# Two PSUM bank rotations made continuous, and a block's transposes split in two through another bank

## The edit

The bank of a pair is its number in the whole program modulo 3, so that every bank is reused three pairs later without exception. The transposes of a new block now both go through `l1_bank`: the first half behind pair 14 of the block's second tile, once layer 1's sum has read that bank, the second half behind pair 0 of the third tile, once ScalarE has copied the first half out. ScalarE's copies move too: the first behind its pair 15 of the second tile, the second behind its pair 0 (and the copy into `x_bank`) of the third tile. Layer 1 still waits for both copies before its first matmul into the bank, behind pair 1. The wait of a_bank 2 for a copy is left only in the first tile.

```diff
-        def bank(par, at, banks):
-
-            n = PAIRS * par + at
-            return n % banks, next(d for d in range(1, 2 * PAIRS) if (n - d) % (2 * PAIRS) % banks == n % banks)
+        def bank(t, at, banks):
+
+            return (PAIRS * t + at) % banks
...
-            def turn_out(b):
+            def turn_out(b, half, turn):
 
                 wait(act, x_rows_out, 128 * b)
-                for half, turn in enumerate(turn_banks):
-                    act.wait_ge(turned, 2 * b + half + 1)
-                    nc.scalar.activation(x_t[:, half * DG:(half + 1) * DG, :].rearrange("p g b -> p (g b)"),
-                                         turn, ACT.Copy).then_inc(turned_out, 1)
+                act.wait_ge(turned, 2 * b + half + 1)
+                nc.scalar.activation(x_t[:, half * DG:(half + 1) * DG, :].rearrange("p g b -> p (g b)"),
+                                     turn, ACT.Copy).then_inc(turned_out, 1)
...
+                    if t % TPB == 1 and at == PAIRS - 1 and t + TPB < T:
+                        turn_out(t // TPB + 1, 0, l1_bank[:, :])
+                    if t % TPB == 2 and at == 0 and t + TPB < T:
+                        turn_out(t // TPB + 1, 1, l1_bank[:, :])
...
-            over_tiles(act, pair_of_tiles, turn_out)
+            over_tiles(act, pair_of_tiles, lambda b: None)
...
-            def transposes(b):
-
-                pe.wait_ge(gathered, 16 * F * (b + 1))
-                starts = isinstance(b, int) and b == 0
-                for half, turn in enumerate(turn_banks):
-                    if half == 0 and not starts:
-
-                        pe.wait_ge(a_scaled, PAIRS * (TPB * (b - 1) + 2) - 2)
-                    if half == 1 and not starts:
-
-                        pe.wait_ge(sum1_added, TPB * (b - 1) + 3)
-                    for k in range(4):
...
+            def transposes(b, half, turn):
+
+                for k in range(4):
...
-                    which, before = bank(par, at, A_BANKS)
-                    wait(pe, a_scaled, PAIRS * t + at + 1 - before)
-                    if par == 0 and at == 2:
-                        pe.wait_ge(turned_out, 2 * b_turned + 1)
-                    group(a_bank[which], j, 2 * HG * g, par).then_inc(a_done, 1)
-                    which, before = bank(par, at, D_BANKS)
-                    wait(pe, d_added, PAIRS * t + at + 1 - before)
-                    group(d_bank[which], j, 2 * HG * g + HG, par).then_inc(d_done, 1)
+                    wait(pe, a_scaled, PAIRS * t + at + 1 - A_BANKS)
+                    if t == 0 and at == 2:
+                        pe.wait_ge(turned_out, 1)
+                    group(a_bank[bank(t, at, A_BANKS)], j, 2 * HG * g, par).then_inc(a_done, 1)
+                    wait(pe, d_added, PAIRS * t + at + 1 - D_BANKS)
+                    group(d_bank[bank(t, at, D_BANKS)], j, 2 * HG * g + HG, par).then_inc(d_done, 1)
+                    if t % TPB == 1 and at == PAIRS - 2 and t + TPB < T:
+                        pe.wait_ge(gathered, 16 * F * (t // TPB + 2))
+                        pe.wait_ge(sum1_added, t + 2)
+                        transposes(t // TPB + 1, 0, l1_bank[:, :])
+                    if t % TPB == 2 and at == 0 and t + TPB < T:
+                        pe.wait_ge(turned_out, 2 * (t // TPB + 1) + 1)
+                        transposes(t // TPB + 1, 1, l1_bank[:, :])
...
-            over_tiles(pe, pair_of_tiles, transposes)
+            over_tiles(pe, pair_of_tiles, lambda b: None)
```

More of the change, by code:

```diff
@@ L418, in tile @@
                         last = nc.scalar.activation(scaled[:, at % (2 * HALF), h * N:(h + 1) * N],
-                                                    a_bank[bank(par, at, A_BANKS)[0]][:, h, :], ACT.Copy,
+                                                    a_bank[bank(t, at, A_BANKS)][:, h, :], ACT.Copy,
                                                     scale=x_now[:, par, j, field:field + 1])
@@ L468, in features2_high @@
                                      ACT.Copy).then_inc(feat_hi, 1)
-            turn_out(0)
+            for half in range(2):
+                turn_out(0, half, turn_banks[half])
             keep_scalars(0)
@@ L610, in tile @@
                         last = nc.vector.scalar_tensor_tensor(
-                            out=mixed[:, slot, cols], in0=d_bank[bank(par, at, D_BANKS)[0]][:, h, :],
+                            out=mixed[:, slot, cols], in0=d_bank[bank(t, at, D_BANKS)][:, h, :],
                             scalar=x_now[:, par, j, field:field + 1], in1=scaled[:, slot, cols],
@@ L688, in _ @@
         def _(pe):
-            def transposes(b):
-                pe.wait_ge(gathered, 16 * F * (b + 1))
-                starts = isinstance(b, int) and b == 0
-                for half, turn in enumerate(turn_banks):
-                    if half == 0 and not starts:
-                        pe.wait_ge(a_scaled, PAIRS * (TPB * (b - 1) + 2) - 2)
-                    if half == 1 and not starts:
-                        pe.wait_ge(sum1_added, TPB * (b - 1) + 3)
-                    for k in range(4):
[L701 to L705, removed]
+            def transposes(b, half, turn):
+                for k in range(4):
+                    f = 4 * (half * 4 + k)
+                    last = nc.tensor.transpose(turn[:, k * P:(k + 1) * P],
+                                               landing[:, f:f + 4, :].rearrange("p f d -> p (f d)"),
+                                               ident[:, :])
+                last.then_inc(turned, 1)
             def layer1(t, k, par, b_turned):
@@ L765, in _ @@
             pe.wait_ge(ident_made, 2)
-            transposes(0)
+            pe.wait_ge(gathered, 16 * F)
+            for half in range(2):
+                transposes(0, half, turn_banks[half])
             pe.wait_ge(turned_out, 2)
```

## The computation

```python
e = jnp.stack([tbl_0[ids[:, 0]], ..., tbl_31[ids[:, 31]]], axis=1)   # (1024, 32 fields, 32)
x0 = prev = e
for W in (filter_0, filter_1):                 # (32*32, 128), (32*128, 128)
    z = jnp.einsum('bhd,bmd->bhmd', x0, prev)  # every field with every row of prev
    cur = jax.nn.relu(jnp.einsum('bpd,pn->bnd', z.reshape(b, h * m, d), W))
    prev = cur
    outs.append(cur)
z = jnp.sum(jnp.concatenate(outs, axis=1), axis=-1)    # (1024, 256)
h = jnp.concatenate([z, dense_ctx], axis=1)
h = jnp.maximum(h @ W_top1 + b_top1, 0.0)
h = jnp.maximum(h @ W_top2 + b_top2, 0.0)
y = h @ W_top3
```

## Baseline

| | before |
|---|---|
| median of 3 executions | 1825.65 us (1825.64 to 1825.66) |
| the profiled execution: own time / span of its records | 1825.45 us / 1823.6 us |
| granted TensorE clock, mean over the span | 0.997 of full speed |
| TensorE matmul busy | 1715.9 us, 94% |
| VectorE / ScalarE / GpSimd busy | 80% / 75% / 82% |
| chain that ended last: TensorE / VectorE / ScalarE | 78% / 11% / 3% |
| start of one matmul of a group to the start of the next, undisturbed (412.24, 412.47, 412.70 us) | 0.23 us |

### Its profile

The page is one execution under the profiler, slowest core; times in us unless marked ns, Lnnn a source line. Parts: engine busy times, 40 slices in busy tenths (PEclk is TensorE's granted clock), DMA queues, the critical chain, the costliest instruction groups (busy, mean ns, idle before and its releaser), DMA issues.

```text
span 1823.6 us, 27538 instructions
## 1 busy us (share of the span) xinstructions
PE 1715.9 (94%) x6904; PEld 1292.3 (71%) x6904; DVE 1459.4 (80%) x4673; ACT 1359.6 (75%) x4479; POOL 1488.4 (82%) x1166
## 2 busy tenths in 40 slices
PE   0199999999999999999999999999999999999998
PEld 0077777777777777777777777777777777777775
DVE  1178888888888888888888888888888888898885
ACT  1168777877778777787778777787777877777784
POOL 7657898889898898978898898979888777777773
PEclk9999999999999999999999999999999999999999
DMA  2322111111111111121112111111111211111000
GB/s 72 97 77 71 46 54 61 58 54 59 61 46 65 61 56 46 55 76 49 47 60 71 48 51 62 53 59 58 62 47 47 75 53 43 51 58 59 26 1 0
DMA packets 68258, 100.08 MB, mean 55 GB/s; under 512 B 8641, under 2 KB 25569, under 8 KB 68098
## 3 DMA queue, kind: packets, MB, share of 16 engines
q1 hardware_dynamic: 59906, 94.11, 14.7%
q0 software_dynamic: 8192, 4.21, 2.4%
HBM read 92.00 MB, written 6.30 MB: 54 GB/s over the span
## 4 chain that ended last, share of the span: by engine, by line
PE 78%; DVE 11%; issue 3%; ACT 3%; DMA 2%; POOL 2%; SPq 1%; DVEq 0%; ACTq 0%
PE l_bank L714 12%; PE d_bank L726 11%; PE d_bank L727 11%; PE d_bank L728 11%; PE a_bank L726 11%; PE a_bank L727 11%; PE a_bank L728 11%; DVE mixed L610 9%; ACT scaled L418 2%; POOL landing L295 2%; DMA xb<-x_rows 2%; PE l_bank L717 1%; DVE sum L581 1%; PE a_bank L806 1%; SPq L253 0%
## 5 line engine op out<-in xcount | busy, mean ns | idle before, releaser
L418 ACT ACTIVATE scaled<-a_bank,x_now 128x128 f32<-128x128 f32 x4096 | 1169.0, 372 | 353.6 <-PE a_bank L728 325.6
L610 DVE SCALAR_TENSOR_TENSOR mixed<-d_bank,x_now,scaled 128x128 f32<-128x128 f32 x4096 | 1136.8, 342 | 263.0 <-ACT scaled L418 253.4
L303 POOL TENSOR_TENSOR pair<-mixed 128x512 f32<-128x512 f32 x512 | 664.7, 1309 | 218.7 <-DVE mixed L610 202.4
L726 PE MATMUL a_bank<-w1h,p_hi 128*128 128x512 f32 x1024 | 507.1, 495 | 10.6 <-DVE p_lo L548 9.6
L726 PE MATMUL d_bank<-w1h,p_hi 128*128 128x512 f32 x1024 | 407.5, 398 | 17.1 <-DVE mixed L610 16.9
L728 PE MATMUL d_bank<-w1h,p_lo 128*128 128x512 f32 x1024 | 405.3, 396 | 0.0
L727 PE MATMUL d_bank<-w1l,p_hi 128*128 128x512 f32 x1024 | 405.1, 396 | 0.0
L728 PE MATMUL a_bank<-w1h,p_lo 128*128 128x512 f32 x1024 | 403.6, 394 | 0.0
L727 PE MATMUL a_bank<-w1l,p_hi 128*128 128x512 f32 x1024 | 403.1, 394 | 0.0
L303 POOL TENSOR_TENSOR a_sum<-pair 128x512 f32<-128x512 f32 x256 | 333.1, 1301 | 20.1
L295 POOL DMA_INDIRECT landing<-in_tbl,ids_now x256 | 251.5, 983 | 54.3 <-issue 30.6
(11 more groups left out here) (85 smaller groups left out, 580.2 us busy)
## 6 DMA issues: line engine op xcount, KB each, us to landing
xb<-x_rows SPq DMA_DIRECT2D x320, 256.0 KB
landing<-in_tbl,ids_now POOLq DMA_INDIRECT x256, 3.5
x_rows<-x_t SPq DMA_DIRECT2D x32, 128.0 KB, 2.7
x_rows<-x_t SPq DMA_DIRECT2D x32, 64.0 KB, 3.7
landing<-in_wt SPq DMA_DIRECT2D x1, 512.0 KB, 6.4
e_ring<-in_wt SPq DMA_DIRECT2D x1, 512.0 KB, 11.3
w<-in_w_pairs SPq DMA_DIRECT2D x1, 256.0 KB, 3.2
mixed<-in_w_swapped SPq DMA_DIRECT2D x1, 256.0 KB, 2.8
```

The lines of the kernel that those rows point to most:

```text
L303: nc.gpsimd.tensor_tensor(out_, in0, in1, ALU.add).then_inc(pool_summed, 1)
L418: last = nc.scalar.activation(scaled[:, at % (2 * HALF), h * N:(h + 1) * N], a_bank[bank(par, at, A_BANKS)[0]][:, h, :], ACT.Copy, scale=x ...
L610: last = nc.vector.scalar_tensor_tensor(out=mixed[:, slot, cols], in0=d_bank[bank(par, at, D_BANKS)[0]][:, h, :], scalar=x_now[:, par, j, ...
L726: nc.tensor.matmul(o, p_hi[:, par, cols], hi, start=True, stop=False)
```

## Measured

The edit saved 0.79% of the run time.

The changed kernel takes 1811.0 us (median of 4; 1810.25 to 1811.74) against 1825.64 us before: a ratio of 0.9921, interval 0.9903 to 0.9938, so 14.6 us less. The profiled execution took 1811.74 us, its span is 1809.9 us, and the granted clock is 0.997 as before.

What follows compares the result with a forecast made beforehand. TensorE was taken to bound the tiles; 19 us gained from d-bank waits less 6 us lost at the blocks' transposes gives 13 us, hence 1812 us, 8 times in 10 between 1803 and 1820 us.

Steps and rivals of the forecast that it cites:

- the wait goes when the reuse is three pairs apart: Even-tile starts: with three pairs between uses of a d bank, TensorE's wait for VectorE goes; one start 1.25 us, otherwise 0.23.
- 19 us from the 24 even tiles that begin inside a block: Even-tile starts inside blocks: removing TensorE's d-bank waits, idle time plus restart, gains about 19 us.
- The idle term: Even-tile starts inside blocks: 24 of the 31 hold about 15 of the 16.9 us of d-bank waits.
- The restart: Even-tile starts inside blocks: each d-bank wait costs 0.17 us on top of its idle time.
- about 6 us lost at the seven blocks' borders: Transposes at block borders: TensorE waits some 0.7 us, layer 1 starts later; about 0.9 us lost per block, 6 in all.
- the handover could eat the gain: Transposes: one-bank handover between TensorE and ScalarE costs 3 us per block, 21 us; about 1828 us; chance of slower 0.05.

## Afterwards

### Why the prediction was right

It said 1812 us (13 us off 1825.65 us is rather 1812.7), and 1811.0 us was measured. The main cause: with the banks of a pair numbered over two tiles (32 pairs, three banks), the d bank (it takes a pair's second group of matmuls, and VectorE drains it) was reused after two pairs wherever an even tile began, and not after three. VectorE was more than a pair behind there, and TensorE, which sets the pace everywhere else, waited. With the rotation of the d banks alone put into the kernel before, it took 1802.1 us instead of 1825.9. The move of the transposes alone took it to 1831.6 us. The change does both and also rotates the a banks (of a pair's first group, drained by ScalarE). No run rotates the a banks alone, but no gain from it is seen: away from the start, the tower and the blocks' borders a tile takes 25.93 us (from its first matmul of layer 2 to the next tile's) in the changed kernel, and 25.93 us as well with the a banks in their old order and only the d banks rotating.

**Right: the wait goes when the reuse is three pairs apart.** The prediction read that the pair needed then had ended before TensorE asked for its bank. In the trace after, at the even tile looked at, the d group's first matmul follows 0.23 us behind the one before it instead of 1.25 us, with VectorE as late as before. Between 140 and 1720 us, 30 waits and 14.4 us of idle time became none.

**Right in sum, with two terms off: 19 us from the 24 even tiles that begin inside a block.** The prediction gave them 15 us of idle time and 0.17 us of restart for each wait. With the transposes moved and the rotation left as it was, exactly these waits remained: 13.2 us in 24 (0.55 us each; over the whole span 15.2 us in 26, less two of 2.0 us in all). In the kernel before they held 13.1 us. The idle term was too large, because two of the 33 waits, 2.0 us, lie elsewhere, near the first tile and the tower, and stay, and the seven at the blocks' borders hold 1.8 us. The restart was too small: it took only the late start of the first matmul. Before the change a d group whose first matmul waited (0.85 us idle, at 413.95 us) had its second 0.34 us later and not 0.23:

```profile
414.29 0.39 PE L727 MATMUL d_bank<-w1l,p_hi 128*128 128x512 f32 x1
```

So a wait costs its idle time and 0.17 + 0.11 = 0.28 us. 24 x (0.55 + 0.28) is 19.9 us. That 19 us came so close is partly luck: the two errors nearly cancel.

**Right: about 6 us lost at the seven blocks' borders.** (A border is where the next block's rows are transposed.) The prediction let TensorE wait 0.7 us before the second half of the transposes, because ScalarE copies the landing (2.1 us) and scales a pair before it copies out the first half, and let layer 1 start 0.9 us later. Measured: seven waits, 4.3 us, the one looked at 0.68 us. From pair 14's d group to layer 1's first matmul it is 7.15 us with the change (355.81 to 362.96) and was 6.44 us (356.72 to 363.16), so 0.71 us later, and the next group another 0.11 us. 7 x 0.82 is 5.7 us, and the move of the transposes alone measured 5.7 us. 19.9 - 5.7 is 14.2 us, and 14.6 us was measured.

**Right that the handover could eat the gain, but it is not large enough.** The strongest way to a slower kernel was a handover of the one bank between TensorE and ScalarE at 3 us per block, a figure worked out from no row; it was 0.8. What makes it is ScalarE's copy of the landing: with that copy moved behind the handover, the waits for ScalarE vanished and the kernel took 1804.8 us. Where it stands in ScalarE's order is thus worth 6.2 us of the changed kernel.

**Not told apart in the prediction: what the change gives up.** The two parts alone are worth -23.8 and +5.7 us, together -18.1, not -14.6. The rest is counted twice: at a block's border both remove the same d wait, the rotation by freeing the bank earlier, the move by making TensorE arrive later. 7 x (0.26 + 0.28) is 3.8 us (the seven waits held 1.8 us). The traces show it: the two tiles around a border take 53.46 us before the change, 52.92 us with the d rotation alone, and 54.25 us with the move of the transposes alone as with the whole change (54.26 us), so at a border the rotation adds nothing to the move. Beside the d rotation the rest of the change therefore costs 8.9 us, the difference between 1811.0 and 1802.1, and it lies at the borders: 1.34 us in each of seven, 9.4 us in the profiled executions. The move takes the transposes out of an a bank, so that the a banks can rotate; whether they could rotate without it was not tried.

The Trainium skill, in "Perfetto Trace Analysis", section "Optimization Strategy", says that the same gap repeating on the engine that should be saturated can mean too little SBUF or PSUM for the next tile, and names the count of buffers first. The trace agrees on the symptom, 30 gaps of 0.48 us on average on a TensorE that is 94% busy; here the count of three was enough, and the order in which the banks were taken was not.

### What to carry to other kernels

When buffers are numbered modulo their count inside a loop body, look at the wrap: if the body's length is no multiple of the count, the first buffers behind the wrap come round early (here after two pairs instead of three), and a small wait that repeats with the body's period on the bounding engine shows it. Price such a wait by the starts of the instructions around it, not by its idle time alone. And change one rotation at a time: between the start-up and the tower the a banks had no wait to remove, and making room for their rotation put a one-bank handover behind a long copy on another engine.

### What the runs showed of the hardware

Here a wait of TensorE costs more than its idle time in the profile. Undisturbed, matmuls of 512 columns start 0.23 us apart while each record lasts 0.39 to 0.40 us; after each of the 33 waits for a d bank the record lasts 0.50 us and the next starts 0.34 us later, at a granted clock of 0.997 on average (the higher level, 2.4 GHz). The idle time begins only where the record before it ends, so 0.17 us of overlap and 0.11 us of slower start come on top, 0.28 us per wait. A whole tile shows the same. These are the first matmul of an even tile, its wait, and the first matmul of the next tile, in the kernel before:

```profile
200.80 0.39 PE L726 MATMUL a_bank<-w1h,p_hi 128*128 128x512 f32 x1
...
202.17 0.50 PE L726 MATMUL d_bank<-w1h,p_hi 128*128 128x512 f32 x1 [0.51 <-DVE mixed L610]
...
227.53 0.39 PE L726 MATMUL a_bank<-w1h,p_hi 128*128 128x512 f32 x1
```

It takes 26.73 us, and 25.93 us where the wait is gone: 0.80 us less for 0.51 us of idle time. Over the whole program rotating the d banks alone took away 31 of the 33 waits and 14.9 us of idle time; with 31 x 0.28 = 8.7 us that is 23.6 us, and 23.8 us was measured. Matmul ends are modelled in these records, so it is the starts and the measured times that carry this.

The Trainium skill, in "TensorE: Matmul & The Clock Gate", section "Step-by-step: what each phase is for", says that in a stream the drain of one matmul overlaps the next, so that 512 columns cost about 216 ns each, while a lone one pays its drain in full. The trace agrees in kind, with 0.23 us in the stream and 0.28 us more around each wait; how much of the 0.28 us is the drain, no run here shows.
